# Gather kernel for a recommendation head: where the rows of the last sequence column are fetched

**Profiler page.** One profiled execution on the slowest core, in us unless ns is written; L12 is line 12 of the kernel. 1 busy time (PEld: TensorE's weight loads), 2 busy tenths in 40 slices (PEclk: granted clock), 3 DMA queues, 4 the chain that ended last, 5 costly groups with the idle time before them and its releaser, 6 DMA issues.

```text
span 8068.2 us, 84499 instructions
## 1 busy us (share of the span) xinstructions
PE 4672.6 (58%) x14593; PEld 2530.8 (31%) x14593; DVE 4708.1 (58%) x5398; ACT 1713.5 (21%) x2819; POOL 6083.6 (75%) x6435
## 2 busy tenths in 40 slices
PE   3556555565556555655555555655565555655565
PEld 2333333332333333333333333333333233323333
DVE  4565566555655556556655565555655665555655
ACT  1222222221222222222222122222222222212222
POOL 7777777777777777777777777777777777777776
PEclk8777777777777777777777777777777777777777
DMA  3222222222222222222222222222222222222221
GB/s 92 56 56 56 55 56 56 56 55 56 55 56 55 56 55 56 55 56 55 56 56 56 55 56 56 56 55 56 56 56 56 55 56 56 56 56 55 56 55 46
DMA packets 306186, 454.96 MB, mean 56 GB/s; under 512 B 161790, under 2 KB 199913, under 8 KB 305734
## 3 DMA queue, kind: packets, MB, share of 16 engines
q0 software_dynamic: 206416, 421.27, 20.6%
q1 hardware_dynamic: 92432, 21.79, 1.2%
q10 hardware_dynamic: 6886, 8.16, 0.3%
HBM read 450.62 MB, written 0.07 MB: 56 GB/s over the span
## 4 chain that ended last, share of the span: by engine, by line
POOL 74%; issue 25%; PE 0%; DVE 0%; POOLq 0%; ACT 0%; DMA 0%; SPq 0%
POOL rows L361 74%; PE ps_h L727 0%; DVE ps_gs L624 0%; POOLq L247 0%; DVE mix L617 0%; DMA rows<-in_item_emb,ids_use 0%; DMA item_no<-in_ids 0%; POOLq L368 0%; DVE hist_sum L583 0%; PE ps_gs L746 0%; POOLq L367 0%; PE ps_gs L764 0%; ACT L416 0%; PE ps_hp L778 0%; DVE g L635 0%
## 5 line engine op out<-in xcount | busy, mean ns | idle before, releaser
L361 POOL DMA_INDIRECT rows<-in_item_emb,ids_use x6400 | 6052.9, 946 | 1955.6 <-issue 1951.9
L727 PE MATMUL ps_h<-w_sb,pairT 128*128 128x512 f32 x3840 | 2035.6, 674 | 7.2
L567 DVE TENSOR_REDUCE rows<-rows 128x128 f32<-128x5376 f32 x128 | 1168.1, 9126 | 1038.2 <-DMA rows<-in_item_emb,ids_use 1038.2
L752 PE MATMUL ps_x<-ident,mix 128*128 128x128 f32 x128 | 60.8, 475 | 2040.4 <-DVE mix L586 2040.4
L727 PEld LDWEIGHTS ps_h<-w_sb,pairT 128*128 128x128 f32 x3840 | 783.0, 218 | 960.2 <-issue 847.1
L727 PE MATMUL ps_h<-w_sb,gT 128*128 128x512 f32 x1536 | 1013.3, 797 | 113.7 <-ACT gT L465 113.7
L624 DVE TENSOR_REDUCE ps_gs<-mix 128x768 f32<-128x4608 f32 x128 | 1027.9, 8030 | 4.4
L752 PEld LDWEIGHTS ps_x<-ident,mix 128*128 128x128 f32 x128 | 23.3, 182 | 2052.2 <-DVE mix L586 2052.2
L764 PE MATMUL ps_gs<-ident,g 128*128 128x128 f32 x768 | 195.5, 427 | 715.1 <-DVE g L635 715.1
L617 DVE TENSOR_TENSOR mix<-att,ps_hp 128x3840 f32<-128x3840 f32 x128 | 531.6, 4153 | 4.4
L452 ACT COPY xT<-ps_x 128x128 f32<-128x128 f32 x128 | 34.0, 265 | 2263.6 <-PE ps_x L752 2263.6
(11 more groups left out here) (109 smaller groups left out, 5045.3 us busy)
## 6 DMA issues: line engine op xcount, KB each, us to landing
mix<-in_item_emb SPq DMA_DIRECT2D x16384, 0.5 KB
rows<-in_item_emb,ids_use POOLq DMA_INDIRECT x6425, 2.5
mm_sb<-in_item_mm SPq DMA_DIRECT2D x128, 64.0 KB, 1.8
w_sb<-in_mlp_w ACTq DMA_DIRECT2D x1, 5376.0 KB, 28.0
ids_raw<-in_ids SPq DMA_DIRECT2D x128, 25.5 KB
item_no<-in_ids SPq DMA_DIRECT2D x128, 0.5 KB, 2.2
cates_sb<-in_cates SPq DMA_DIRECT2D x128, 11.0 KB
w_sb<-in_mlp_w ACTq DMA_DIRECT2D x1, 512.0 KB
```

Of the source, the lines that this page charges most:

```text
L361: return nc.gpsimd.indirect_dma_start(out=dst, out_offset=None, in_=item_emb, in_offset=bass.IndirectOffsetOnAxis(ap=ids_use[:, j, column: ...
L567: nc.vector.tensor_reduce(rows[:, j, L, :], rows[:, j, 0:FIRST_ROWS, :].rearrange("p l d -> p d l"), AX.X, ALU.add).then_inc(rows_a_summed, 1)
L727: return nc.tensor.matmul(ps_h1[:], lhsT, w1_sb[:, k, :], start=False, stop=stop)
```

**Old kernel.**

- median of 3 runs: 8071.23 us (8070.53 to 8086.35)
- profiled execution: 8070.0 us, span 8068.2 us
- granted TensorE clock, mean: 0.756
- GpSimd busy: 6083.6 us (75%)
- VectorE busy: 4708.1 us (58%)
- TensorE matmul busy: 4672.6 us (58%)
- ACT busy: 1713.5 us (21%)
- DMA traffic: 454.96 MB, mean 56 GB/s

**Task.**

```python
B, L, D, V = 16384, 50, 128, 91718
id_feat = item_emb[item_id]                       # one row of the table per item
seq_emb = item_emb[item_seq]                      # 50 rows of the table per item
mask = item_seq == 0
seq_emb = jnp.where(mask[..., None], 0.0, seq_emb)
hist_feat = seq_emb.sum(1) / jnp.clip(count_of_not_masked, 1.0)
x = stack([0, like_feat, view_feat, id_feat, img_feat, hist_feat])   # img_feat: matmul, layer norm, gelu
...                                               # attention over the 6 nodes, gates, bilinear pairs
h1 = gelu(bn1(c @ mlp_w1 + mlp_b1)); h2 = gelu(bn2(h1 @ mlp_w2 + mlp_b2))
out = sigmoid(h2 @ mlp_w3 + mlp_b3)               # one number per item
```

**Patch.** GpSimd gathers 49 columns instead of 50 in every tile but the first two. Column 49 is fetched one row at a time, like the item's own row: 112 rows of it by ACT and 16 by SyncE. SyncE takes its 16 after the 128 item rows. ACT issues its 112 in pieces between its waits: 28 before it waits for `mmT_ready`, 4 behind the copy of `mmT`, 4 before the wait for `img_pre_ready`, 60 at the end of `early`, 9 before the wait for `h1_pre_ready` and 7 behind the copy of `h1T`; four loads of offset registers lie between them. VectorE makes the offsets of both columns, with two more small operations for each tile, and waits for the new rows before its second reduction. On both queues every batch of offsets has registers of its own, used directly (`donate=True`), where before one set of 32 was loaded and copied. GpSimd's 28 gathers behind the last tile, whose results nobody read, are gone.

```diff
+SP_ROWS = 16
...
+    ACT_BATCHES = [(0, 32), (32, 64), (64, 96), (96, P - SP_ROWS)]
...
+        def opening(i):
+
+            return isinstance(i, int) and i == 0
+
...
+            def load_row_no(row, j):
+                sp.dma_start(row_no[0:1, j, :, :], ids[bass.ds(row, P), 0:L + 1:L].rearrange("p c -> c p").unsqueeze(0),
+                             allow_slow_non_contiguous=True).then_inc(row_no_loaded[j], 16)
+
+            item_bytes = [mix[:, j, 3, 0, :].bitcast(mybir.dt.uint8) for j in range(SLOTS)]
+            col_bytes = [rows[:, j, L - 1, :].bitcast(mybir.dt.uint8) for j in range(SLOTS)]
             table_bytes = item_emb.bitcast(mybir.dt.uint8).rearrange("v d -> (v d)").unsqueeze(0)
-            item_bytes = [mix[:, j, 3, 0, :].bitcast(mybir.dt.uint8) for j in range(SLOTS)]
+
+            batch_no = numbers()
+
+            def load_offsets(j, column, start, stop):
+
+                batch = next(batch_no)
+                regs = [sp.alloc_register(f"sp_off{batch}_{k}") for k in range(stop - start)]
+                sp.load(regs, row_off[0:1, j, column, start:stop])
+                return [sp.snap(r, donate=True) for r in regs]
 
             def load_item_rows(j):
 
                 for q in range(P // BATCH):
-                    sp.load(offset_regs, item_off[0:1, j, q * BATCH:(q + 1) * BATCH])
-                    if q == P // BATCH - 1:
-                        sp.sem_inc(item_off_taken, 1)
-                    offsets = [sp.snap(r) for r in offset_regs]
+                    offsets = load_offsets(j, 0, q * BATCH, (q + 1) * BATCH)
                     for k in range(BATCH):
                         p = q * BATCH + k
                         sp.dma_start(item_bytes[j][p:p + 1, :], table_bytes[:, bass.ds(offsets[k], 4 * D)]
                                      ).then_inc(item_rows_landed[j][q], 16)
+
+            def load_col_rows(j):
+
+                offsets = load_offsets(j, 1, P - SP_ROWS, P)
+                for k in range(SP_ROWS):
+                    p = P - SP_ROWS + k
+                    sp.dma_start(col_bytes[j][p:p + 1, :], table_bytes[:, bass.ds(offsets[k], 4 * D)]
+                                 ).then_inc(sp_rows_landed[j], 16)
 
             def tile(i, j, first, last):
 
@@ -326,8 +352,11 @@
                 sp.sem_inc(loads_begun, 1)
                 if not last:
                     load_ids(row, j)
-                    load_item_no(row, j)
+                    load_row_no(row, j)
                 load_item_rows(j)
+                if not opening(i):
+                    load_col_rows(j)
+                sp.sem_inc(sp_off_taken, 1)
                 if not first and not (last and j == SLOTS - 1):
                     before, after = value(sp, SLOTS * i + j), value(sp, (SLOTS * i + j + 1) * P)
...
-                for k in range(FIRST_ROWS, L):
+                for k in range(FIRST_ROWS, L if opening(i) else L - 1):
                     gather(rows[:, j, k, :], j, k).then_inc(rows_b_landed[j], 16)
 
...
@@ -415,12 +414,43 @@
 
                 nc.scalar.activation(unused[:], ln_eps[:], function)
 
-            def early(i, j):
+            col_bytes = [rows[:, j, L - 1, :].bitcast(mybir.dt.uint8) for j in range(SLOTS)]
+            table_bytes = item_emb.bitcast(mybir.dt.uint8).rearrange("v d -> (v d)").unsqueeze(0)
+
+            batch_no = numbers()
+
+            def load_offsets(j, q):
+
+                start, stop = ACT_BATCHES[q]
+                batch = next(batch_no)
+                regs = [act.alloc_register(f"act_off{batch}_{k}") for k in range(stop - start)]
+                act.load(regs, row_off[0:1, j, 1, start:stop])
+                if q == len(ACT_BATCHES) - 1:
+                    act.sem_inc(act_off_taken, 1)
+                return [act.snap(r, donate=True) for r in regs]
+
+            def load_rows(j, q, offsets, start, stop):
+
+                for k in range(start, stop):
+                    p = ACT_BATCHES[q][0] + k
+                    act.dma_start(col_bytes[j][p:p + 1, :], table_bytes[:, bass.ds(offsets[k], 4 * D)]
+                                  ).then_inc(act_rows_landed[j][q], 16)
+
+            def early(i, j, rows_of=None):
 
                 n = value(act, SLOTS * i + j + 1)
+                if rows_of is not None:
+                    act.wait_ge(ids_ready, value(act, SLOTS * rows_of[0] + rows_of[1] + 1))
+                    act.sem_inc(act_rows_begun, 1)
+                    to = rows_of[1]
+                    offsets = load_offsets(to, 0)
+                    load_rows(to, 0, offsets, 0, 28)
 
                 act.wait_ge(mmT_ready, n)
                 nc.scalar.copy(mmT[:], ps_x[:, 0:P]).then_inc(mmT_copied, 1)
+                if rows_of is not None:
+                    load_rows(to, 0, offsets, 28, 32)
+                    offsets = load_offsets(to, 1)
 
                 act.wait_ge(cate_rows_ready, n)
                 nc.scalar.copy(mix[:, j, 1:3, 0, :], ps_cate[:, 0:2 * D].rearrange("p (n d) -> p n d", n=2))
@@ -429,20 +459,32 @@
 
                 act.wait_ge(meanvar_ready, n)
                 nc.scalar.activation(ln_std[:], ln_mv[:, 1:2], ACT.Sqrt, bias=ln_eps[:, 0:1]).then_inc(std_ready, 1)
+                if rows_of is not None:
+                    load_rows(to, 1, offsets, 0, 4)
                 act.wait_ge(img_pre_ready, n)
                 nc.scalar.activation(mix[:, j, 4, 0, :], img_pre[:], ACT.Gelu).then_inc(img_ready, 1)
                 act.wait_ge(idimgT_ready, n)
                 nc.scalar.copy(xT[:, 2:4, :], ps_x[:, 2 * P:4 * P].rearrange("p (n s) -> p n s", n=2)
                                ).then_inc(idimgT_copied, 1)
                 bring_table(ACT.Exp)
-
-            def hidden_layers(i, j):
+                if rows_of is not None:
+                    load_rows(to, 1, offsets, 4, 32)
+                    offsets = load_offsets(to, 2)
+                    load_rows(to, 2, offsets, 0, 32)
+
+            def hidden_layers(i, j, rows_of=None):
 
                 n = value(act, SLOTS * i + j + 1)
+                if rows_of is not None:
+                    to, q = rows_of[1], len(ACT_BATCHES) - 1
+                    offsets = load_offsets(to, q)
+                    load_rows(to, q, offsets, 0, 9)
                 act.wait_ge(h1_pre_ready, n)
                 nc.scalar.activation(h1[:], ps_h1[:], ACT.Gelu).then_inc(h1_ready, 1)
                 act.wait_ge(h1T_ready, n)
                 nc.scalar.copy(h1T[:].rearrange("p k s -> p (k s)"), ps_h1[:]).then_inc(h1T_copied, 1)
+                if rows_of is not None:
+                    load_rows(to, q, offsets, 9, ACT_BATCHES[q][1] - ACT_BATCHES[q][0])
                 act.wait_ge(h2_pre_ready, n)
                 nc.scalar.activation(ps_h2, ps_h2, ACT.Gelu).then_inc(h2_ready, 1)
 
@@ -454,7 +496,7 @@
                 act.wait_ge(e_shifted, n)
                 nc.scalar.activation(att[:], leaky, ACT.Exp).then_inc(att_exp_ready, 1)
                 if not first:
-                    hidden_layers(*preceding(i, j))
+                    hidden_layers(*preceding(i, j), None if last and j == SLOTS - 1 else following(i, j))
                     bring_table(ACT.Exp)
 
                 act.wait_ge(v_ready, n)
@@ -467,7 +509,7 @@
                 act.wait_ge(se_a_ready, n)
                 nc.scalar.activation(se_e[:], se_a[:], ACT.Exp, scale=-1.0).then_inc(se_e_ready, 1)
                 if not last or j + 1 < SLOTS:
-                    early(*following(i, j))
+                    early(*following(i, j), None if last else (i + 1, j))
 
             early(0, 0)
             over_tiles(act, tile)
@@ -480,21 +522,28 @@
 
         @block.vector
         def _(dve):
-            def make_ids(n, count_loaded, j, first=False):
+            def make_ids(n, count_loaded, j, sp_taken=None, act_taken=None):
 
 
                 dve.wait_ge(ids_loaded[j], count_loaded)
                 nc.vector.tensor_scalar(is_pad[:, j, :], ids_raw[:, j, 1:L + 1], 0.0, None, ALU.is_equal
                                         ).then_inc(pad_known, 1)
-                dve.wait_ge(item_no_loaded[j], count_loaded)
-                if not first:
-                    dve.wait_ge(item_off_taken, value(dve, n - SLOTS))
-                nc.vector.tensor_scalar(item_off[0:1, j, :], item_no[0:1, j, :], float(4 * D), None, ALU.mult)
+                dve.wait_ge(row_no_loaded[j], count_loaded)
+                if sp_taken is not None:
+                    dve.wait_ge(sp_off_taken, sp_taken)
+                if act_taken is not None:
+                    dve.wait_ge(act_off_taken, act_taken)
+                nc.vector.tensor_scalar(row_off[0:1, j, 0, :], row_no[0:1, j, 0, :], float(4 * D), None, ALU.mult)
+                nc.vector.tensor_scalar(col_pad[:], row_no[0:1, j, 1, :], 0.0, float(ZERO_ROW * 4 * D), ALU.is_equal,
+                                        ALU.mult).then_inc(col_pad_known, 1)
                 dve.wait_ge(pad_known, n)
```

(48 more changed lines are left out.)

**Estimate beforehand.** GpSimd bounded before; with the change ACT's late history copy would: 44.7 + 1.3 + 21.3 = 67.3 us a tile, less up to 1.5, taken as 66.0. So 126 x 3.4 = 430 us more: 8500 us, range 8010 to 8660.

**Outcome.** Run time went up by 6.2%.

The changed kernel takes 8574.69 us (8574.22 to 8577.88) where the one before, timed beside it on the same chip, takes 8078.79 us. The ratio is 1.0615, with a 95% interval of 1.0596 to 1.0633: 6% slower. The profiled execution has a span of 8575.6 us and a mean granted TensorE clock of 0.716, where it was 0.756.

What follows compares the result with a forecast made beforehand.

Steps and rivals of the forecast that it cites:

- The main cause: ACT's wait before the history copy: 60 rows and a register load take 21.3 us against 17.95, 3.4 us too much.
- The pieces ahead of ACT's shorter waits: On ACT's queue, the row pieces before the shorter waits were said to about fill those waits.
- The price of a row and of a load: From SyncE's queue in the kernel before: about 0.32 us a row, 2.1 us a load of offset registers.
- The size: Tile time of the changed kernel: 65.8 to 67.3 us, taken as 66.0, so 430 us more for the kernel.
- Four rows ahead of the image row: On ACT's queue, 4 row issues ahead of the image row were to add 1.3 us to a tile.
- The overlap of rows with the table load: On ACT, rows issued while the table load and its dummy run were to save up to 1.5 us a tile.
- which still fits into 61.3: SyncE's queue: 144 rows and 5 loads take 57 us, plus some 3 us, within a 61.3 us tile.
- the other side: Fresh registers remove each DMA's move, a row costs 0.25 us, GpSimd bounds at 61.3 us, 7915 us; faster had chance 0.24.
- the worth of the gather taken off GpSimd: One gather fewer in 126 tiles: 61.3 us a tile and 158 us less, if nothing else came to bound.

**Why the prediction was right, and where its terms were off.**

**The main cause, forecast and shown.** The prediction said that ACT's queue has no room for the rows it is given: 60 row DMAs and a register load go into a wait that had 17.95 us, they take 21.3 us, the history copy comes late, and the tile's whole chain with it. That is what happens. The piece takes 21.5 us in the tile looked at, ACT's copy is held by its own queue's issuing in 126 tiles, and the kernel went from 8078.8 to 8574.7 us. GpSimd, which held 74% of the chain that ended last, holds 1% now. With this piece alone added to the kernel before, and nothing moved off GpSimd, it took 8588.5 us. With 32 of the piece's rows replaced by one DMA of as many bytes it took 7977.3 us. With 8 rows fewer it took 8162.0 us. It is the time for issuing and not the number of bytes. The pieces ahead of ACT's shorter waits did fit, as forecast: behind the 28 rows the copy of `mmT` was still released by TensorE in 127 tiles, behind the 9 rows the first gelu of the hidden layers in 122. The Trainium skill, "DMA: Bandwidth & Descriptors", section "Issuing engines are not separate DMA queues", says that starting DMAs from several engines saves only the sequencers' time for starting them, and calls that time usually small beside the DMA itself. Here the saving is real for GpSimd, but 60 rows of 0.32 us are a third of a tile.

**The price of a row and of a load.** The prediction took both from the records of SyncE's queue in the kernel before: 0.32 us a row and 2.1 us for a load of 32 registers. On ACT in the changed kernel 54 rows with a load between them take 19.65 us, which is 54 x 0.32 + 2.3. Both terms carried over from one queue to the other.

**The size, 66.0 us a tile forecast, 66.5 us measured.** It came near because errors cancelled, and that is luck. Four rows ahead of the image row were priced at 1.3 us and cost nothing: ACT's queue had issued them before the square root ahead of them had run, and the image row's activation started 1.61 us after that one as before. The overlap of rows with the table load, put at "up to 1.5 us", was 1.8 us: the first rows went out at 4120.01, while the copy that ends `early` was still running, and the dummy behind the table load ended at 4121.82. Two terms were missing. The loop's jump costs ACT 2.7 us where it had cost 0.1, and tiles with a jump in them are 2.9 us longer on the mean, or 1.4 us a tile; with half as many jumps the kernel took 8469.6 us. And TensorE's granted clock in the chain, between its levels of 1.2 and 2.4 GHz, fell on the mean of 117 tiles from 0.84 to 0.81, while the chain became 0.4 us longer. With eight rows fewer the clock was 0.86 and the chain 0.6 us shorter than in the change. What sets the moment at which the clock rises after TensorE's wait was not isolated.

**The step that failed: "which still fits into 61.3".** SyncE was put at 57 us for 144 rows and five loads plus some 3 us, and so out of the picture. In the run where 32 of ACT's 60 rows are one DMA, SyncE never waits for indices, and its tile takes 60.9 us, and 62.9 us with the loop's jump, which had been left out here too: the kernel before already shows it, 2.7 us between SyncE's branch and its next instruction:

```profile
L247 SPq COMPARE_BRANCH  x1: 58/58/58, 4092.4 to 4092.4; - x1
L247 SPq FUSED_REGOPS  x1: 55/55/55, 4095.1 to 4095.1; - x1
```

The mean of 61.9 us is above GpSimd's 61.2. Behind ACT's 66.5 us it does not show, but it would have made the forecast for the other side wrong: with ACT's piece cut short in this way the kernel took 7977.3 us and not 7915. Only when SyncE's 16 rows were one DMA too did it take 7918.1 us. So the worth of the gather taken off GpSimd, put at 158 us, was right: 8072.0 less 7918.1 is 154 us.

**The way to the other side** (the 60 rows fit and the kernel takes 7915 us) rested on fresh registers doing away with the move beside each row. They do not. The changed kernel's records of SyncE for one batch, and of ACT's register loads (ns min/median/max):

```profile
L336 SPq MOVE mix<-in_item_emb x32: 29/29/38, 4031.2 to 4041.3; - x32
L336 SPq DMA_DIRECT2D mix<-in_item_emb x32: 227/228/291, 4031.3 to 4041.4; - x32
```

```profile
L427 ACTq TENSOR_LOAD <-row_off x504: 1186/2238/2508, 107.1 to 8470.1; - x168
```

The move stays and a row still costs 0.32 us. What the registers save is the copy after each load: 128 item rows took 50.70 us on SyncE before and take 48.49 us now, 0.7 us for each of the three loads between them.

**What to carry to other kernels.**

Before DMA issues are moved from a bounding engine to one with a low busy share, count the time of its queue, issue by issue, wait by wait, round one tile: here ACT was 21% busy, but its longest wait held 18 us and was given 21.5. Price a row and a register load from the records of a queue that already does them, and add the loop's jump once for each pass if the body of that queue is or becomes long. Then do the same sum for every other queue that takes a share, since the next bound may lie close behind: here SyncE's 61.9 us a tile lay above the 61.2 us to which GpSimd had been relieved.

**What the runs showed of the hardware that was not expected.**

- The jump back of the loop costs ACT's queue 0.1 us before and 2.7 us with 224 row issues more in its body (2.6 us with 120 more). SyncE's queue, which issues 256 rows a pass in the kernel before, takes 2.7 us for it there and 2.4 us in the run where one DMA on ACT replaces 32 rows; GpSimd's and VectorE's take 0.3 us before. The instruction traffic of the whole run is 3.66 MB before, 6.73 MB in the change, and 5.71 MB in the change with half as many jumps.
- DMA issues that stand behind an activation in ACT's program go out while that activation or a table load still runs, where the waits between them are already met: 6 rows went out in the 1.9 us in which a copy, a table load and the short activation behind it ran, and 4 rows that stand behind the square root went out between 4047.45 and 4048.85 us, ahead of its start at 4049.33.
- A register load from SBUF takes 2.24 us for 32 registers on ACT and 2.13 us on SyncE, and 1.19 us at the least, for 16. Loads whose registers nobody uses are absent from the traces of both runs that had such loads.
- Issue time lost by one engine cost more than itself: 8 issues less shortened the stretch that they fill by 2.8 us a tile, and TensorE's chain by 0.6 us, at a granted clock of 0.86 in place of 0.81.
